# The query side of a linear attention, moved block by block into the edge loop of a graph kernel

## The edit

The query stage is taken out. The transposed block goes to DRAM (`xnT_kept`) while the first stage runs, and comes back through two buffers. In turn g of the edge loop block g passes through the query side with its nodes along the partitions: query products at the head of the turn, ELU, one product with context and sum of k together (`ctxk`), scaling, transposes, projection; the addition to `x_sb` stands at the head of the next turn. All of it uses PSUM bank 3, so the destination scores lose that bank: both halves now use bank 2, the second after VectorE has taken the first. The source one-hots lie in two buffers, not three, and are made in the turn before their use; the break sums, the relation one-hots and the first one-hots are made during the first six node blocks; the accumulator is zeroed early; the loop is unrolled by six.

```diff
-        xnT_all = arena2[:, 0:FC * NB * P].rearrange("p (c n) -> p c n", c=FC)
-        oh = [... for t in (weights[:, 0:2048], weights[:, 2048:4096], spare[:, :])]
+        oh = [... for t in (weights[:, 0:2048], spare[:, :])]
...
             def store_rows(b, s):
+                sp.wait_ge(S("xnT_ready"), b + 1)
+                sp.dma_start(xnT_d.ap()[ds(b * P, P), :], xnT[:, s, :, :].rearrange("p c n -> p (c n)")).then_inc(S("xnT_stored"), 16)
...
+            def load_xq(b):
+                if b >= 2:
+                    sp.wait_ge(S("q_ps"), b - 1)
+                sp.dma_start(xq[:, b % 2, :, :].rearrange("p c n -> p (c n)"), xnT_d.ap()[b * P:(b + 1) * P, :]).then_inc(S(f"xq_here{b % 2}"), 16)
...
# ScalarE, in its turn
-                if more:
-                    square(n + 1, (u + 2) % 3, 0, 6)
+                so = (u + 1) % 2
+                if messages:
+                    square(n, so, 0, 4)
+                if lin:
+                    act.wait_ge(S("q_ps"), g_ + 1)
+                    s_.activation(q_relu, pb[3][:, 0:FC * P], ACT.Relu).then_inc(S("qrelu_ready"), 1)
+                    s_.activation(q_exp, pb[3][:, 0:FC * P], ACT.Exp).then_inc(S("qexp_ready"), 1)
...
                 s_.activation(rows[:, slot, :, F:ROW], pb[0][:, 0:P].rearrange("p (t h) -> p t h", h=H), ACT.Copy).then_inc(S("w_ready"), 1)
+                if lin:
+                    act.wait_ge(S("attT_ps"), g_ + 1)
+                    s_.activation(attT_lin[:, :, :].rearrange("p c n -> p (c n)"), pb[3][:, 0:FC * P], ACT.Copy).then_inc(S("attT_ready"), 1)
...
# TensorE, in its turn
+                def query():
+                    pe.wait_ge(S(f"xq_here{u % 2}"), (third + u // 2 + 1) * 16)
+                    pe.wait_ge(S("lin_added"), g_ + 1)
+                    for c in range(FC):
+                        for f in range(FC):
+                            ins = mm(pb[3][:, c * P:(c + 1) * P], wqT[:, f, c * P:(c + 1) * P], xq[:, u % 2, f, :], start=f == 0, stop=f == FC - 1)
+                    ins.then_inc(S("q_ps"), 1)
+                def attend():
+                    pe.wait_ge(S("q_ready"), g_ + 1)
+                    for c in range(FC):
+                        ins = mm(pb[3][:, c * (P + 4):(c + 1) * (P + 4)], q_lin[:, c, :], ctxk[:, c, :], start=True, stop=True)
+                    ins.then_inc(S("att_ps"), 1)
+                def turn_over():
+                    pe.wait_ge(S("att_scaled"), g_ + 1)
+                    for c in range(FC):
+                        ins = tr(pb[3][:, c * P:(c + 1) * P], att_lin[:, c * P:(c + 1) * P], ident[:, :])
+                    ins.then_inc(S("attT_ps"), 1)
+                def project():
+                    pe.wait_ge(S("attT_ready"), g_ + 1)
+                    for c in range(FC):
+                        ins = mm(pb[3][:, F:2 * F], attT_lin[:, c, :], wprojT[:, c, :], start=c == 0, stop=c == FC - 1)
+                    ins.then_inc(S("lin_ps"), 1)
...
                 mm(pb[4][:, 0:P], a_src[...], ident[:, :], start=False, stop=True).then_inc(S("scoreT_ps"), 1)
+                if lin:
+                    query()
                 send(0, 3)
...
                 ins.then_inc(S("seg0_ps"), 1)
+                if lin:
+                    attend()
                 send(4, 6)
...
-                send(11, 13)
+                send(11, 12)
+                if lin:
+                    turn_over()
+                send(12, 13)
                 if more:
                     sum_relations(n + 1)
+                if lin:
+                    project()
                 send(13, 16)
...
# VectorE, in its turn
+                def add_lin():
+                    m = TAIL if last_lin else P
+                    dve.wait_ge(S("lin_ps"), g_)
+                    xb = x_sb[0:m, ds(g_ - 1, 1), :].rearrange("p b f -> p (b f)")
+                    tt(xb, xb, pb[3][0:m, F:2 * F], ALU.add).then_inc(S("lin_added"), 1)
+                def elu():
+                    dve.wait_ge(S("qexp_ready"), g_ + 1)
+                    stt(q_lin[:, :, :].rearrange("p c n -> p (c n)"), q_exp, 1.0, q_relu, ALU.min, ALU.add).then_inc(S("q_ready"), 1)
+                def scale_lin():
+                    dve.wait_ge(S("att_ps"), g_ + 1)
+                    parts = pb[3][:, 0:FC * (P + 4)].rearrange("p (c k) -> p c k", c=FC)
+                    own.link(ts(den_lin[:, :, :], parts[:, :, P:P + 4], 1e-6, None, ALU.max))
+                    own.link(v.reciprocal(den_lin[:, :, :], den_lin[:, :, :]))
+                    tt(att_lin..., parts[:, :, 0:P]..., den_lin..., ALU.mult).then_inc(S("att_scaled"), 1)
...
                 if messages:
+                    if inner or 1 <= g_ <= NB:
+                        add_lin()
                     weigh(0)
...
                     weigh(1)
+                if lin:
+                    elu()
                 add(0, 3)
...
+                if more:
+                    dst_scores(n + 1, 0)
                 add(3, 6)
...
                     weigh(3)
+                if lin:
+                    scale_lin()
                 if more:
-                    dst_scores(n + 1)
+                    dst_scores(n + 1, 1)
                 add(6, 16)
```

More of the change, by code:

```diff
@@ L167, in build @@
         spare = sb("spare", [P, 2048])
-        oh = [t.rearrange("p (t d) -> p t d", t=SG) for t in (weights[:, 0:2048], weights[:, 2048:4096], spare[:, :])]
+        oh = [t.rearrange("p (t d) -> p t d", t=SG) for t in (weights[:, 0:2048], spare[:, :])]
         nat = weights[:, 0:2048]
@@ L194, in build @@
         vones = mixing([P, 2, FC, P + 1])
-        ctx_bd = sb("ctx_bd", [P, FC, P])
-        ks_bd = sb("ks_bd", [P, FC, P])
+        ctxk = sb("ctxk", [P, FC, P + 4])
         ctx_sb = sb("ctx_sb", [P, FC, P + 1])
[L198 to L205, removed]
+        spread = mixing([P, 1024])
+        q_lin = sb("q_lin", [P, FC, P])
+        att_lin = sb("att_lin", [P, FC * P])
+        attT_lin = sb("attT_lin", [P, FC, P])
+        den_lin = sb("den_lin", [P, FC, 4])
         bproj_r, bout_r = kphi[0:1, 0, :], kphi[0:1, 1, :]
-        iota_i = qT0[:, 0, :].bitcast(I32)
-        spread = attT[:, :, :].rearrange("p c n -> p (c n)")
+        iota_i = kmin[:, :, :].rearrange("p s f -> p (s f)").bitcast(I32)
         SLOTS = 18
-        LOOPS = (NSG - 3) // 3
+        LOOPS = (NSG - 3) // 6
         idle = sb("idle", [P, 2])
-        ohT = edging([P, SG, P])
         sel = edging([P, R, SG, H])
@@ L230, in build @@
         below = edging([P, P])
+        ohT = edging([P, SG, P])
         wT = edging([P, P])
@@ L323, in _, with load_dst @@
             sp.dma_start(dstl_d.ap().rearrange("(c p) e -> p c e", p=P), step_row[:, :, C_DST:C_DST + P]).then_inc(S("dstl_stored"), 16)
+            def load_dst(n):
+                if n >= 1:
+                    sp.wait_ge(S("dst_bc_taken"), n)
+                sp.dma_start(dst_bc[:, :, :].rearrange("p t e -> p (t e)"), bass.AP(dstl_d, n * SG * P, [[0, P], [1, SG * P]])).then_inc(S("dst_bc_here"), 16)
+            sp.wait_ge(S("dstl_stored"), 16)
+            load_dst(0)
             def store_rows(b, s):
+                sp.wait_ge(S("xnT_ready"), b + 1)
+                sp.dma_start(xnT_d.ap()[ds(b * P, P), :], xnT[:, s, :, :].rearrange("p c n -> p (c n)")).then_inc(S("xnT_stored"), 16)
                 for k in range(2):
@@ L335, in _ @@
             store_rows(FULL, 0)
+            def load_xq(b):
+                if b >= 2:
+                    sp.wait_ge(S("q_ps"), b - 1)
+                sp.dma_start(xq[:, b % 2, :, :].rearrange("p c n -> p (c n)"), xnT_d.ap()[b * P:(b + 1) * P, :]).then_inc(S(f"xq_here{b % 2}"), 16)
+            sp.wait_ge(S("xnT_stored"), 16 * NB)
+            sp.wait_ge(S("kv_ps"), NB)
+            load_xq(0)
+            load_dst(1)
+            load_xq(1)
             def load_ffn(sem_, jobs):
@@ L342, in _ @@
             tiled = lambda name: a[name].rearrange("(c p) k -> p c k", p=P)
[L344 to L351, removed]
+            load_dst(2)
             sp.wait_ge(S("slice2_zeroed"), 1)
@@ L404, in _ @@
             own.link(g.memset(tile_row[:, :, C_BLK + 1], 0.0))
-            own.link(g.memset(ctx_bd[:, :, :], 0.0))
-            own.link(g.memset(ks_bd[:, :, :], 0.0))
+            own.link(g.memset(ctxk[:, :, :], 0.0))
             own.link(g.memset(vones[:, :, :, P:P + 1], 1.0))
@@ L425, in _ @@
                                      bass.IndirectOffsetOnAxis(tcol_i[:, 3, c:c + 1].bitcast(U32), 0)).then_inc(S("steps_here"), 16)
+            pool.wait_ge(S("dstl_stored"), 16)
+            pool.wait_ge(S("cols_taken"), 4)
+            pool.wait_ge(S("brk_taken"), -(-NSG // 3))
+            g.memset(arena2[:, :], 0.0).then_inc(S("acc_zeroed"), 1)
             pool.wait_ge(S("xnT_ps"), NB)
@@ L442, in gather @@
                                          bass.IndirectOffsetOnAxis(idxT[:, k:k + 1].bitcast(U32), 0)).then_inc(S(f"rows_here{g_ % 3}"), 16)
[L443 to L447, removed]
+            for g_ in range(NSG):
```

(162 more changed lines are left out.)

72 lines of the change are left out of this document (21 added, 51 removed).

## The program it belongs to

```python
xn = _layernorm(x)
x = x + gnn(xn, W, attn_src, attn_dst, edges, types) + mix(xn, Wq, Wkv, Wproj, bproj)
x = x + ffn(_layernorm(x))

def mix(x):
    q = elu(x @ Wq.T) + 1                       # heads of 32
    k, v = elu(x @ Wk.T) + 1, x @ Wv.T
    D_inv = 1 / maximum(einsum(q, k.sum(nodes)), 1e-6)
    attn = einsum(q, einsum(k, v)) * D_inv      # context summed over all nodes first
    return attn @ Wproj.T + bproj
def gnn(x):
    h = einsum(x, W)                            # a row for each node and relation
    s = leaky_relu(h_src . attn_src + h_dst . attn_dst)
    w = exp(s - maximum(segment_max(s, dst), 0))
    return segment_sum(h_src * w, dst) / segment_sum(w, dst)
```

## The kernel as it stood

| | |
|---|---|
| time, median of 3 (range) | 1207.92 us (1206.07 to 1211.46) |
| profiled execution: time, span | 1210.42 us, 1208.1 us |
| TensorE busy (matmul) | 986.6 us, 82% |
| VectorE busy | 761.3 us, 63% |
| ScalarE busy | 581.4 us, 48% |
| GpSimd busy | 486.0 us, 40% |
| mean granted TensorE clock | 0.927 of full speed |

### Its profile

One profiled execution on the slowest core, in us unless ns is written; L12 is line 12 of the kernel. 1 busy time (PEld: TensorE's weight loads), 2 busy tenths in 40 slices (PEclk: granted clock), 3 DMA queues, 4 the chain that ended last, 5 costly groups with the idle time before them and its releaser, 6 DMA issues.

```text
span 1208.1 us, 17903 instructions
## 1 busy us (share of the span) xinstructions
PE 986.6 (82%) x4694; PEld 731.8 (61%) x4695; DVE 761.3 (63%) x1614; ACT 581.4 (48%) x1344; POOL 486.0 (40%) x515
## 2 busy tenths in 40 slices
PE   3999999999697697887777787777777737998798
PEld 2877777777354575665656565656566412433587
DVE  3622222224699267878888877878788885777233
ACT  2234343432323366666666656666665015774143
POOL 3100000003474207777777767777775051333000
PEclk9799999999798669899999989999999868999599
DMA  8122222222331315445454545454552100000011
GB/s 263 47 108 107 107 107 107 107 107 108 102 103 36 117 37 180 140 148 158 141 178 138 177 125 177 141 174 141 157 162 78 35 18 0 0 0 1 1 52 54
DMA packets 42400, 125.10 MB, mean 104 GB/s; under 512 B 9731, under 2 KB 21249, under 8 KB 35842
## 3 DMA queue, kind: packets, MB, share of 16 engines
q0 software_dynamic: 20288, 57.31, 17.2%
q1 hardware_dynamic: 18366, 64.28, 13.7%
q10 hardware_dynamic: 3716, 3.15, 0.8%
HBM read 93.16 MB, written 31.55 MB: 103 GB/s over the span
## 4 chain that ended last, share of the span: by engine, by line
PE 57%; DVE 25%; issue 6%; ACT 5%; DVEq 4%; POOL 2%; SPq 1%; DMA 0%; ACTq 0%; POOLq 0%
PE bank L801 15%; PE bank L895 10%; DVE arena L1260 5%; PE bank L866 5%; PE bank L880 4%; PE bank L1057 4%; PE bank L790 3%; DVE work L1220 3%; DVE arena L1251 3%; DVE work L1182 3%; DVE work L1229 2%; DVEq L51 2%; PE bank L977 2%; PE bank L984 2%; ACT work L670 2%
## 5 line engine op out<-in xcount | busy, mean ns | idle before, releaser
L441 POOL DMA_INDIRECT arena<-table,idxT x416 | 400.0, 961 | 200.8 <-issue 116.4
L1260 DVE TENSOR_TENSOR arena<-arena,bank 128x264 f32 x416 | 177.8, 427 | 73.0 <-PE bank L895 59.9
L895 PE MATMUL bank<-arena,weights 128*128 128x264 f32 x576 | 165.7, 422 | 40.1 <-DVE arena L1260 25.2
L801 PE MATMUL bank<-arena,spare 128*128 128x264 f32 x800 | 190.2, 392 | 7.1 <-ACT arena L527 7.1
L801 PEld LDWEIGHTS bank<-arena,spare 128*128 128x128 f32 x800 | 149.6, 192 | 31.2 <-ACT arena L527 7.5
L895 PEld LDWEIGHTS bank<-arena,weights 128*128 128x128 f32 x576 | 104.3, 201 | 63.5 <-DVE arena L1260 30.1
L866 PE MATMUL bank<-adst,work 128*128 x832 | 112.1, 293 | 18.4 <-issue 18.4
L1154 DVE COPY arena<-bank 128x264 f32<-128x264 f32 x100 | 43.2, 432 | 131.6 <-PE bank L801 131.6
L1251 DVE TENSOR_TENSOR arena<-arena,bank 128x1024 f32<-128x1024 f32 x104 | 124.8, 1202 | 1.7 <-ACT arena L624 1.1
L866 PEld LDWEIGHTS bank<-adst,work 128*128 128x128 f32 x832 | 108.0, 210 | 27.1 <-issue 26.1
L429 POOL TENSOR_TENSOR x_sb<-x_sb,bproj_b 128x6400 f32<-128x6400 f32 x1 | 13.7, 13698 | 253.8 <-PE bank L783 253.8
(11 more groups left out here) (268 smaller groups left out, 1512.4 us busy)
## 6 DMA issues: line engine op xcount, KB each, us to landing
dst_bc<-dstl SPq DMA_DIRECT2D x26, 1024.0 KB, 5.3
table<-arena SPq DMA_DIRECT2D x25, 1056.0 KB, 3.9
arena<-table,idxT POOLq DMA_INDIRECT x416
x_sb<-in_x SPq DMA_DIRECT2D x1, 3072.0 KB
out<-spare SPq DMA_DIRECT2D x24, 128.0 KB
arena<-in_L_gnn_W ACTq DMA_DIRECT2D x1, 2048.0 KB
tiles<-arena SPq DMA_DIRECT2D x1, 1032.0 KB, 5.8
weights<-in_L_mix_Wkv ACTq DMA_DIRECT2D x1, 512.0 KB
```

The lines of the kernel that those rows point to most:

```text
L441: g.indirect_dma_start(rows[:, g_ % 3, t, :], None, table_rows, bass.IndirectOffsetOnAxis(idxT[:, k:k + 1].bitcast(U32), 0)).then_inc(S(f" ...
L801: ins = mm(pb[2 + r % 2][:, 0:ROW], xnT[:, s, c, :], w_t[:, c, r, :], start=(c == 0), stop=(c == FC - 1))
L895: mm(sums[(u * SG + t) % 3][:, 0:ROW], oh[mo][:, t, :], rows[:, slot, t, :], start=True, stop=True).then_inc(S("msg_ps"), 1)
L1260: tt(at, at, sums[(u * SG + t) % 3][:, 0:ROW], ALU.add).wait_op(S("acc_added"), added_before, "sem-ge").then_inc(S("acc_added"), 1)
```

## Timing with the edit

Change in run time: +1.2%.

The changed kernel takes 1225.86 us (median of 4, 1217.12 to 1226.07) against 1209.69 us of the kernel before beside it: a ratio of 1.0119, 95% interval 1.0067 to 1.0172. It is slower by 1.2%. The time lies in the range that was given, but on the other side of the forecast.

What follows compares the result with a forecast made beforehand. The prediction took VectorE to bound both the query stage and the edge loop's turns. From 1208 us it took 72 us gained and added 70 us of longer turns, giving about 1206 us, range 1182 to 1234.

Steps and rivals of the forecast that it cites:

- a gain of 72 us: Before the edge loop: turn 0 starts near 364 us against 432, 67 us gained, plus perhaps 5 us from the table copy.
- a loss of 70 us: Edge loop: the query side adds 2.8 us to each of 25 turns, 70 us in all.
- the sum: Whole kernel: 1208 - 72 + 70, about 1206 us.
- the 1.9 us on VectorE: Each turn: VectorE takes on addition, ELU, maximum, reciprocal and scaling, an estimated 1.6 us, 1.9 with the waits.
- the 1.1 us of gap: Near a turn's end: transposes and projection lengthen VectorE's 1.78 us gap behind the relation-sum matmuls by about 1.1 us.
- The gathers set the start: Ahead of the loop: gathers have nothing to hide under; the first runs at 319.1 us, sixteen make 20 us.
- 364 was forecast: Start of the edge loop: turn -1 starts near 344 us and turn 0 near 364 us, against 432 us.
- forecast 1.6: VectorE in each turn: the added addition, ELU, maximum, reciprocal and scaling take an estimated 1.6 us before waits.
- The rival that was named: Edge loop: projection and transposes wait for ScalarE, turn grows 3.8 us, time 1231 us; no own chance, slower overall 0.36.

## Looking back

### Why the prediction was wrong

**The forecast.** It set a gain of 72 us (the stage of the query side and the ramp behind it) against a loss of 70 us (2.8 us in each of 25 turns, a turn being one pass of the edge loop) and gave 1206 us, no slower than the kernel before. Measured: 1225.9 us, 1.2% slower. The step that failed is the sum: the form of the loop, unrolled by six, had no term in it. It cost 17.7 us as measured with the query side left out, and writing the loop out in the changed kernel gives back 27 us. The two terms that were there both came out about 10 us larger than forecast, and by luck these errors cancelled. The working also has a slip: the 1.9 us on VectorE and the 1.1 us of gap that it names for a turn make 3.0 us, not 2.8, and 1211 us, not 1206.

**The main cause.** VectorE's loop over the turns was made longer, and each time it jumps back VectorE now stands still for 4.3 to 4.6 us, waiting for nothing that the profile shows; TensorE, which waits for it, stands still too, and its granted clock falls to 0.50. The two turns that end so take 32.1 and 29.7 us, and 23.5 and 23.7 us where there is no jump. With this loop written out as straight code and nothing else changed, the kernel takes 1199.07 us instead of 1225.86 and is faster than the kernel before (ratio 0.9895, 0.9851 to 0.9939). With the loop of six turns put into the kernel before and nothing else, that kernel takes 1235.1 us instead of 1207.8 (ratio 1.0214, 1.0145 to 1.0283).

**The gain was larger than forecast.** Turn 1 starts at 380.4 us instead of 459.3, 78.9 us earlier; the forecast's 72 us, less 2.8 for the query side in turn 0, made 69. The gathers set the start, as forecast: the first runs at 312.2 us, and sixteen take 20 us. Turn 0 came sooner than forecast (first weighting at 347.9 us, where 364 was forecast), but it takes 30.4 us, against 25.3 in the kernel before, since it waits for its second group.

**The cost of the query side was 77 us in 24 turns, against 67.** Without the query side the stretch of these turns (1 to 24) takes 512.8 us instead of 589.7: 3.2 us a turn, where 2.8 was forecast. Its parts fit where they can be read: on VectorE the busy time of a turn goes from 16.8 to 18.2 us in the mean (1.4 us, forecast 1.6), and the gap behind the relation sums from 1.78 to 2.67 us (0.9 us, forecast 1.1). At full clock a turn in the loop goes from 20.4 to 22.9 us. The rest, about 0.7 us a turn, is laid to the clock, which the forecast left out: TensorE does little at the head of each turn (0.75 us of work in 2 us), and nearly once a turn its granted clock falls behind that to 0.50, 1.2 GHz. Over the stretch it is 0.87, against 0.94 without the query side and 0.97 before the change. Giving TensorE 840 columns of useless work a turn in that place raised it to 0.93 and made the kernel 11 us faster (1214.5 us), so more work is not by itself what lowers it. That these falls come to nearly every turn here and came to few before was read, not explained: turns of 20.4 us mostly escaped them.

**The sum.** 78.9 us gained; 76.9 us for the query side; 17.7 us by which the same kernel without its query side still exceeds the kernel before in those 24 turns, 512.8 against 495.1, which is the two jumps: four turns of 25.3 to 26.0 us instead of 20.4, 20.9 us together, less 3 us in the others. Net 15.7 us, the difference of the two profiled spans (1223.9 and 1208.1) but for rounding. The split depends on the order in which the parts are taken out: with straight code, so without a jump, the 24 turns with the query side take 565.1 us, 70.0 us more than before the change.

**The rival that was named fell.** The strongest way to a slower kernel was to be a projection that waits for ScalarE. In 25 turns the projection waited for ScalarE once, for 0.3 us, so the time ended near that rival's 1231 us for another reason.

**What stays open.** Straight code gives 27 us. The two turns with a gap account for 14.6 us of it, 8.9 us being the gaps. For the other 12 us the trace shows two things, which no run parts: the idle time laid to "issue" ahead of the rescaling falls from 7.3 to 1.1 us in all, and the granted clock over the 24 turns rises from 0.87 to 0.91. Nor was it tried why a loop of three turns jumps without a gap in the kernel before and with one in the changed kernel, where each turn has more instructions: with it VectorE stood still at all five jumps, 4.0 to 4.4 us each. The Trainium skill's page "Runtime: NRT & Kernel Launch", section "Instruction fetch mechanics", says that most engines hold two pages of instructions, fetched in sequence, and that a taken branch to a target outside them waits for a transfer of that page. The trace agrees in kind: gaps of 3.7 to 4.9 us behind the jump alone, and in the instruction queue q14 39 packets with two jumps over six turns and 47 with five over three, against 32 with straight code. In each of the thirteen gaps, over five kernels, a packet of that queue was under way; in the 8 us around each of the six jumps of the kernel before, which have no gap, there is none. No run here shows the size at which the gap sets in, or that this transfer is what the engine waits for.

### What to carry to other kernels

A change that lengthens a loop's body can have a price at the jump back that no instruction shows: look ahead of the first instruction of each pass for some us of idle time laid to "issue" (4 to 5 us here), and write the loop out, or keep it short, if it is there. When work moves from a stage of its own into a loop that another engine limits, count what it adds to a turn, and then look at what the longer turn does to the granted clock. Run the change once without its work: what is left over the kernel before is the price of its form.

### What the runs showed of the hardware

- A jump back in VectorE's loop went with 3.7 to 4.9 us of standing still in the five kernels with a gap (changed, with useless work on TensorE, without query side, loop of three turns, kernel before with a loop of six), and with no such gap in the kernel before, whose loop of three turns jumps six times. TensorE and ScalarE kept their loops of six turns in the kernel with VectorE's straight code, and no such gap is left there.
- Behind the gap the granted clock of TensorE was 0.63 to 0.73 over the next turn of 23 to 26 us in the two kernels with the long loop and no query side in it: beside the 4 to 5 us of the stop, the next turn lost 3 to 6 us. In the changed kernel the clock behind the gap was low for about 7 us, and the next turn took 22.7 to 22.8 us, no more than a turn at full clock there.
- Useless work on TensorE in a thinly used place raised the granted clock of the loop from 0.87 to 0.93 and took 11 us off the kernel; beside straight code it gave 7 us, within the noise.
